# Second cross attention: keys laid out twice for one load, another order of the loads, queries made inside the loop

**Profiler page.** One profiled execution on the slowest core, in us unless ns is written; L12 is line 12 of the kernel. 1 busy time (PEld: TensorE's weight loads), 2 busy tenths in 40 slices (PEclk: granted clock), 3 DMA queues, 4 the chain that ended last, 5 costly groups with the idle time before them and its releaser, 6 DMA issues.

```text
span 519.3 us, 8536 instructions
## 1 busy us (share of the span) xinstructions
PE 436.3 (84%) x3313; PEld 343.7 (66%) x3313; DVE 356.1 (69%) x860; ACT 211.0 (41%) x427; POOL 101.8 (20%) x104
## 2 busy tenths in 40 slices
PE   1999899999999993317789665999998897989996
PEld 0887788888888881104334343777776554789995
DVE  5584989877766426898611575788886586676663
ACT  3553523415322011133000285787874043237661
POOL 4145088550000000000100232344420100000000
PEclk9999999999999997558799977899999998999999
DMA  8970200000001009970611899437606200008820
GB/s 274 353 198 1 81 1 2 0 1 0 2 1 52 30 0 351 377 244 1 242 30 54 172 367 264 89 81 165 163 1 232 94 1 1 0 1 273 304 75 22
DMA packets 38330, 59.75 MB, mean 115 GB/s; under 512 B 1144, under 2 KB 31368, under 8 KB 38288
## 3 DMA queue, kind: packets, MB, share of 16 engines
q1 hardware_dynamic: 38288, 59.18, 37.1%
HBM read 58.92 MB, written 0.26 MB: 114 GB/s over the span
## 4 chain that ended last, share of the span: by engine, by line
PE 68%; DVE 14%; issue 7%; SPq 4%; DMA 3%; ACT 3%; POOL 1%; POOLq 0%; DVEq 0%; ACTq 0%
PE bank L1684 11%; PE scores L1647 9%; PE scores L1989 5%; PE scores L2173 5%; PE bank L2019 3%; PE scores L2004 2%; PE scores L1666 2%; PE bank L2004 2%; DMA sb_xnt<-in_ctxt 2%; PE scores L2191 2%; PE scores L1542 2%; SPq L384 2%; PE bank L2191 2%; PE scores L1579 2%; PE scores L1921 1%
## 5 line engine op out<-in xcount | busy, mean ns | idle before, releaser
L575 POOL TENSOR_TENSOR sb_kd<-sb_xnt,sb_kd 64x1024 fp32r<-64x1024 f32 x16 | 38.0, 2380 | 49.7 <-ACT sb_kd L749 49.6
L768 ACT ACTIVATE sb_prob<-sb_prob,sb_nmax 128x1024 f32<-128x1024 f32 x32 | 36.7, 1148 | 17.3 <-DVE sb_nmax L1335 17.1
L1647 PE MATMUL scores<-sb_cols_hi,sb_qs 128*128 128x512 f32 x128 | 40.1, 415 | 1.1 <-ACT sb_prob L667 1.1
L519 POOL TENSOR_TENSOR sb_rstd<-sb_var,sb_half 128x2 f32<-128x2 f32 x8 | 5.6, 704 | 179.8 <-DVE sb_var L877 179.7
L665 ACT ACTIVATE sb_prob<-scores,sb_nmax 128x1024 f32<-128x1024 f32 x16 | 17.8, 1112 | 56.5 <-DVE sb_nmax L983 56.5
L1333 DVE CUSTOM_DVE_ANT_0 sb_prob<-scores,sb_maskb 128x1024 f32<-128x1024 f32 x32 | 38.9, 1214 | 0.0
L1542 PE MATMUL scores<-sb_identb 128*128 128x512 bf16 x97 | 25.6, 427 | 12.8 <-DVE sb_pt L1230 12.8
L977 DVE TENSOR_REDUCE sb_mx<-scores 128x1 f32<-128x1024 f32 x16 | 19.6, 1224 | 17.6 <-PE scores L1652 17.5
L1684 PE MATMUL bank<-sb_pt,sb_ctx 128*128 128x256 f32 x128 | 29.0, 379 | 0.0
L2004 PE MATMUL scores<-sb_ident,sb_prob 128*128 128x128 f32 x128 | 20.5, 286 | 9.4 <-ACT sb_pt L741 5.6
L1542 PEld LDWEIGHTS scores<-sb_identb 128*128 128x128 bf16 x97 | 10.5, 110 | 26.8 <-issue 18.4
(11 more groups left out here) (500 smaller groups left out, 1181.1 us busy)
## 6 DMA issues: line engine op xcount, KB each, us to landing
sb_xnt<-in_ctxt SPq DMA_DIRECT2D x16, 512.0 KB, 6.8
sb_ctx<-in_ctx SPq DMA_DIRECT2D x6, 1024.0 KB, 11.3
sb_ring<-in_w1b SPq DMA_DIRECT2D x4, 1024.0 KB, 9.6
sb_ring<-in_w2b SPq DMA_DIRECT2D x4, 1024.0 KB, 10.2
sb_wA<-in_w1b SPq DMA_DIRECT2D x4, 1024.0 KB, 5.3
sb_wA<-in_w2b SPq DMA_DIRECT2D x4, 1024.0 KB, 8.1
sb_ring<-in_w2a SPq DMA_DIRECT2D x3, 1024.0 KB, 7.6
sb_ring<-in_w1a SPq DMA_DIRECT2D x2, 1024.0 KB, 7.4
```

The lines of the kernel that those rows point to most:

```text
L575: pool.tensor_tensor(kd[N:P, n % HALVES, :], kraw[N:P, n // 2 % 2, n % 2, :], kd[N:P, n % HALVES, :].bitcast(F32), ALU.subtract).then_inc( ...
L768: act.activation(smd[:, k % 2, :], smd[:, k % 2, :], ACT.Exp, bias=nmax[:, k:k + 1], scale=1.0 / 16.0, accum_out=sums[:, k, 0:1]).then_inc ...
L1647: mm(bk(j), qs[k % 2][:, part, c, :], columns[:, c, j * 512:(j + 1) * 512], start=n == 0, stop=n == 3 * KC - 1)
```

**Old kernel.**

| what | value |
|---|---|
| time, median of 3 runs | 520.44 us |
| profiled execution, its own time | 521.04 us |
| its span | 519.3 us |
| TensorE busy | 436.3 us (84%) |
| VectorE busy | 356.1 us (69%) |
| ScalarE busy | 211.0 us (41%) |
| GpSimd busy | 101.8 us (20%) |
| GpSimd L575, the rest of the keys | 16 of 2,380 ns |
| VectorE L1333, mask and maximum | 32 of 1,214 ns |
| VectorE L1317, rest of the queries (4 instructions for one quarter) | 1.65 us |
| ScalarE table load ahead of the first exponential, at 307.09 us | 1.28 us |
| granted TensorE clock, 296 to 308 / 308 to 322 / 322 to 330 / 330 to 391 us | 0.72 / 0.86 / 0.61 / 1.00 |
| DMA rate, the same stretches | 329 / 302 / 79 / 105 GB/s |

**Reference program.**

```python
def _L1_xattn_ref(q, k, v, mask, Wq, Wk, Wv, Wo, bo):
    qh = jnp.einsum('nqhd,ed->nqhe', q.reshape(4, 64, 16, 16), Wq)
    kh = jnp.einsum('nkhd,ed->nkhe', k.reshape(4, 1024, 16, 16), Wk)
    vh = jnp.einsum('nkhd,ed->nkhe', v.reshape(4, 1024, 16, 16), Wv)
    energy = jnp.einsum('nqhd,nkhd->nhqk', qh, kh)
    energy = jnp.where(mask == 0, jnp.float32(-1e+20), energy)
    attention = jax.nn.softmax(energy / jnp.float32(256 ** 0.5), axis=3)
    out = jnp.einsum('nhqk,nkhd->nqhd', attention, vh)
    return out.reshape(4, 64, 256) @ Wo.T + bo

x = x + _L0_ffn_ref(_layernorm(x, axis=-1), ...)
x = x + _L1_xattn_ref(_layernorm(x, axis=-1), ctx_1024, ctx_1024, mask, ...)
```

**Patch.** The key input is laid out on the host with its rows doubled (`keys`), so that one DMA fills all 128 partitions where two filled 64 each. The first key load and the first context load are issued once the hidden products of the experts are done (`h_psum`), the others in another order, with the loads of the two experts (`load_expert`) between later key loads. The high parts of the first two key tiles are made ahead of the Gelu, an exponential of one column follows the Gelu, and GpSimd makes two key rests, then waits for the root and the output of the layer norm before the third. Two query quarters are made ahead of the loop on each engine and two inside it, and their PSUM banks are 6, 7, 6, 7.

```diff
--- before.py
+++ after.py
@@ -56,7 +56,7 @@
 CAP = P
 KD_AHEAD = 3
 KEYS_VECTOR = 6
-DQ_BANKS = (6, 7, 4, 5)
+DQ_BANKS = (6, 7, 6, 7)
 HALVES = 4
 PTD = 8
 MASKED = -1e20
@@ -407,12 +407,9 @@
 
             def load_keys_d(n):
 
-                b, g = divmod(n, G)
                 if n >= 2:
                     sp.wait_ge(sem["kd_lo"], 2 * (n - 1))
-                src = ctxt_in[b][g * P:(g + 1) * P, :].rearrange("(s p) n -> p s n", s=2)
-                for i in range(2):
-                    sp.dma_start(kraw[i * N:(i + 1) * N, n % 2, :, :], src).then_inc(sem[f"ctxt{n % 2}"], 16)
+                sp.dma_start(kraw[:, n % 2, :, :], ctxt_in[n]).then_inc(sem[f"ctxt{n % 2}"], 16)
 
             def load_ctx_d(b):
 
@@ -421,18 +418,21 @@
                 sp.dma_start(ctx(b % 2)[:, :, :], ctx_in[b].rearrange("(k p) c -> p k c", p=P)).then_inc(sem[f"ctx{b % 2}"], 16)
 
 
+            sp.wait_ge(sem["h_psum"], 4)
+            load_keys_d(0)
+            load_ctx_d(0)
+
             sp.wait_ge(sem["eo_psum"], 2)
-            load_keys_d(0)
             load_keys_d(1)
-            load_ctx_d(0)
+            load_keys_d(2)
             load_ctx_d(1)
-
-            for n in range(E, E + 2):
-                load_expert(n)
-
-            for n in range(2, 7):
-                load_keys_d(n)
+            load_keys_d(3)
+            load_expert(E)
+            load_keys_d(4)
+            load_expert(E + 1)
+            load_keys_d(5)
             load_ctx_d(2)
+            load_keys_d(6)
             load_keys_d(7)
             load_ctx_d(3)
             sp.wait_ge(sem["sd_psum"], TILES_D)
@@ -565,12 +565,17 @@
 
             pool.wait_ge(sem["s_ready"], TILES_A)
             pool.memset(arena_q[:, 3072:4096], 0.0).then_inc(sem["zeroed"], 1)
-            for n in range(2, 6):
+            for n in range(2, 5):
                 norm_root(n)
 
-
-            pool.wait_ge(sem["rstd_ready"], 6)
+            pool.wait_ge(sem["rstd_ready"], 5)
             for n in range(TILES_D // 2):
+                if n == 2:
+
+                    pool.wait_ge(sem["kd_lo"], 2)
+                    norm_root(5)
+                    pool.wait_ge(sem["rstd_ready"], 6)
+                    pool.wait_ge(sem["norm_out"], 3)
                 pool.wait_ge(sem["kd_hi"], n + 1)
                 pool.tensor_tensor(kd[N:P, n % HALVES, :], kraw[N:P, n // 2 % 2, n % 2, :], kd[N:P, n % HALVES, :].bitcast(F32),
                                    ALU.subtract).then_inc(sem["kd_lo"], 1)
@@ -729,35 +734,42 @@
                 for n in range(2):
                     act.wait_ge(sem["h_psum"], 2 * q + n + 1)
                     act.activation(hs[:, q, n * 512:(n + 1) * 512], bk(2 * q + n), ACT.Gelu).then_inc(sem["h_done"], 1)
+
+            def ptd_evac(k):
+
+                act.wait_ge(sem["ptd_psum"], 2 * k + 1)
+                if k >= PTD:
+
+                    act.wait_ge(sem["sd_used"], PAIRS * (k // PAIRS - 1))
+                act.activation(ptd[k % PTD][:, 0:4, :].rearrange("p a n -> p (a n)"), bk(4), ACT.Copy).then_inc(sem["ptd_lo"], 1)
+
+            def keys_hi(n):
+
+                act.wait_ge(sem[f"ctxt{n // 2 % 2}"], 16 * (n // 4 + 1))
+                if n >= HALVES:
+
+                    act.wait_ge(sem["sd_psum"], 2 * (n - HALVES + 1))
+                act.activation(kd[:, n % HALVES, :], kraw[:, n // 2 % 2, n % 2, :], ACT.Copy).then_inc(sem["kd_hi"], 1)
+
+
+            for n in range(2):
+                keys_hi(n)
             act.wait_ge(sem["z_in"], 1)
             act.activation(xl[:, :, :], xa[:, :, :], ACT.Gelu).then_inc(sem["z_done"], 1)
 
-            def ptd_evac(k):
-
-                act.wait_ge(sem["ptd_psum"], 2 * k + 1)
-                if k >= PTD:
-
-                    act.wait_ge(sem["sd_used"], PAIRS * (k // PAIRS - 1))
-                act.activation(ptd[k % PTD][:, 0:4, :].rearrange("p a n -> p (a n)"), bk(4), ACT.Copy).then_inc(sem["ptd_lo"], 1)
-
-            def keys_hi(n):
-
-                act.wait_ge(sem[f"ctxt{n // 2 % 2}"], 32 * (n // 4 + 1))
-                if n >= HALVES:
-
-                    act.wait_ge(sem["sd_psum"], 2 * (n - HALVES + 1))
-                act.activation(kd[:, n % HALVES, :], kraw[:, n // 2 % 2, n % 2, :], ACT.Copy).then_inc(sem["kd_hi"], 1)
-
-
-            for n in range(KD_AHEAD):
-                keys_hi(n)
-            for half in range(HALVES):
+            act.activation(tiny[:, 14:15], ones[:, 0:1], ACT.Exp)
+            keys_hi(2)
+
+            def queries_d(half):
+
                 act.wait_ge(sem["qf_psum"], half + 1)
                 for h in range(HG // 2):
                     ins = act.activation(qd_hi[:, half, :, h, :], bk(DQ_BANKS[half])[:, 0:T * P].rearrange("p (b n) -> p b n", b=B),
                                          ACT.Copy, scale=block4[:, h:h + 1])
                 ins.then_inc(sem["qd_hi"], 1)
 
+            queries_d(0)
+            queries_d(1)
             for k in range(TILES_D + 2):
                 if k >= 2:
                     ptd_evac(k - 2)
@@ -767,6 +779,8 @@
                     act.wait_ge(sem["sm_ready"], k + 1)
                     act.activation(smd[:, k % 2, :], smd[:, k % 2, :], ACT.Exp, bias=nmax[:, k:k + 1], scale=1.0 / 16.0,
                                    accum_out=sums[:, k, 0:1]).then_inc(sem["expd_done"], 1)
+                if k < 2:
+                    queries_d(2 + k)
 
 
             act.wait_ge(sem["qe_psum"], 2)
@@ -1319,7 +1333,6 @@
                 ins.then_inc(sem["qd_lo"], 1)
 
             queries(0)
-            queries(1)
 
             def max_d(k):
 
@@ -1366,9 +1379,8 @@
                     ptd_evac(k - 2)
                 if k < TILES_D:
                     max_d(k)
-                if k == 0:
-                    queries(2)
-                    queries(3)
+                if k < HALVES - 1:
+                    queries(k + 1)
                 if k >= 4 and k % PAIRS == 0:
                     inverse_sums(k // PAIRS - 1)
                 if k >= 10 and k % PAIRS == 2:
@@ -1971,9 +1983,17 @@
 
             keep_clock(bk(0), 20)
             turn_x(xl, 3)
-            for half in range(HALVES):
+
+            def queries_d(half):
+
                 g, i = divmod(half, 2)
+                if half >= 2:
+
+                    pe.wait_ge(sem["qd_lo"], half - 1)
                 mm(bk(DQ_BANKS[half])[:, 0:T * P], gbd[:, i, :], xt[:, g, :], start=True, stop=True).then_inc(sem["qf_psum"], 1)
+
+            queries_d(0)
+            queries_d(1)
 
             def scores_d(k):
 
@@ -1993,9 +2013,6 @@
             def turn_d(k):
 
                 pe.wait_ge(sem["expd_done"], k + 1)
-                if k == 0:
-
-                    pe.wait_ge(sem["qd_lo"], HALVES)
                 for j in range(2):
                     if k >= 1:
                         pe.wait_ge(sem[("ptd_lo", "ptd_hi")[j]], k)
@@ -2012,6 +2029,9 @@
                         pe.wait_ge(sem[f"ctx{b % 2}"], 16 * (b // 2 + 2))
                     pe.wait_ge(sem["ptd_lo"], PAIRS * (n + 1))
                     pe.wait_ge(sem["ptd_hi"], PAIRS * (n + 1))
+                    if n < 2:
+
+                        pe.wait_ge(sem["qd_lo"], n + 3)
                     if n >= 2:
                         pe.wait_ge(sem["od_done"], n - 1)
                 for q in (2 * part, 2 * part + 1):
@@ -2264,8 +2286,10 @@
     }
     x = a["x"].reshape(B * N, C)
     ctx = a["ctx_1024"]
+
+    keys = np.tile(ctx.transpose(0, 2, 1).reshape(B * G, 2, N, S).transpose(0, 2, 1, 3), (1, 2, 1, 1))
     arrays = {
-        "x": x, "ctx": ctx, "ctxt": ctx.transpose(0, 2, 1), "mask": a["mask_1x1xSxS2_ik1"][0, 0],
+        "x": x, "ctx": ctx, "ctxt": keys, "mask": a["mask_1x1xSxS2_ik1"][0, 0],
         "cols": np.concatenate([packed[n] for n in COLS], axis=1),
         "rows": np.concatenate([a["L0_xattn_bo"], a["L0_attn_b_proj"], a["L0_ffn_next_b"], a["L1_xattn_bo"]])[None, :],
         "erows": np.concatenate([a["L0_ffn_b1"], a["L0_ffn_b2"], a["L1_ffn_b2"]], axis=1),
```

More of the change, by code:

```diff
@@ L731, in _ @@
                     act.activation(hs[:, q, n * 512:(n + 1) * 512], bk(2 * q + n), ACT.Gelu).then_inc(sem["h_done"], 1)
-            act.wait_ge(sem["z_in"], 1)
-            act.activation(xl[:, :, :], xa[:, :, :], ACT.Gelu).then_inc(sem["z_done"], 1)
             def ptd_evac(k):
@@ L749, in keys_hi @@
                 act.activation(kd[:, n % HALVES, :], kraw[:, n // 2 % 2, n % 2, :], ACT.Copy).then_inc(sem["kd_hi"], 1)
-            for n in range(KD_AHEAD):
+            for n in range(2):
                 keys_hi(n)
-            for half in range(HALVES):
+            act.wait_ge(sem["z_in"], 1)
+            act.activation(xl[:, :, :], xa[:, :, :], ACT.Gelu).then_inc(sem["z_done"], 1)
+            act.activation(tiny[:, 14:15], ones[:, 0:1], ACT.Exp)
+            keys_hi(2)
+            def queries_d(half):
                 act.wait_ge(sem["qf_psum"], half + 1)
```

**Outcome.** New time over old: 0.9848, so faster.

The changed kernel took 513.51 us (median of 4 runs, 512.92 to 514.05); the kernel before took 520.12 us (median of 4, 519.41 to 523.72). The ratio is 0.9848 with a 95% interval of 0.981 to 0.9885: 6.6 us or 1.3% faster by the medians.

The account below looks back on a forecast made before the run. TensorE was taken to bound the loop's steady part, and ScalarE, held by the late third key load, its start. Savings of 2.0 + 7.0 = 9.0 us off 520.4, less about 0.5, gave 512 us, range 507 to 516.

Parts of the forecast that it names:

- the layer norm's two instructions being free of GpSimd: Ahead of the queries: with the third key rest moved behind, the pair drops from 2.76 toward 0.73 us, saving about 2.0 us.
- the end of the stall and the pace behind it: Loop, tiles 0 to 7: third key load ahead of experts, VectorE pace about 18 us instead of 25.0, saving about 7 us.
- the doubled keys move the same bytes in one DMA: Key loads: the doubled layout moves unchanged bytes in a single DMA, priced at nothing.
- a load queued behind two expert loads: Loop start: the third key load lands last, holding ScalarE; TensorE stands idle 5.56 us ahead of the turn of tile 3.
- GpSimd beside VectorE at the end of the experts: End of the experts: GpSimd now runs beside VectorE's work, part of a loss of about 0.5 us.
- a low clock in the queries: Queries: the clock may still fall there, part of the same loss of about 0.5 us.
- everything after the loop shifts by the same time: Behind the loop: all later work moves earlier with the loop's gain, with no further loss priced.
- The rival: Loop: a later key load stalls ScalarE once or twice for 5.56 us; two stalls give 523 us; chance of slower 0.04.

**Why the prediction held, and where its steps missed.**

The main cause of the measured 6.6 us is the end of a stall in the loop. In the kernel before, ScalarE, which takes its work in order, stood 5.5 us for the third key load, and TensorE stood idle 5.56 us with it and then ran at half clock. The loop from the scores of tile 0 to those of tile 7 took 25.0 us before and 18.9 after. With the new order of the loads put alone into the kernel before it took 18.1 us, and the kernel 515.9 us instead of 520.3; with the new layout of the keys alone it took 18.4 us, and the kernel 517.4 us. The second cause is GpSimd's key rests beside the two VectorE instructions that write the layer norm's output: in the changed kernel with only GpSimd's wait for the norm taken out these two took 2.85 us instead of 0.74, and the scores of tile 0 came 9.4 us behind their start instead of 6.3. That kernel took 516.5 us and the changed one 513.5, a difference that the times alone do not make certain.

Point by point:

- The forecast gave 2.0 us to the layer norm's two instructions being free of GpSimd: right, 2.76 to 0.74 us. The scores of tile 0 even came 2.9 us earlier, since TensorE's wait for the pair was shorter and it kept the full clock for the turn of x (0.66 us against 1.11) and the first query products. That the clock goes with such a wait was not in the sum.
- The forecast gave 7.0 us to the end of the stall and the pace behind it (25.0 to about 18 us): 6.0 us were measured, for the first tiles took 18.9 us. The chain of waits of the changed kernel runs through ScalarE there, through exponential, query quarter, key tile, exponential and query quarter from 305.1 to 311.3 us, and not through VectorE, to which the forecast gave the pace. Which engine it is depends on the clock: in the changed kernel with its key loads in two halves, where TensorE stayed at half clock until 310 us, the chain ran through VectorE for much of the way and the seven tiles took 20.6 us. The two errors of the sum cancel by luck: together 9.0 us were forecast and 9.0 measured at tile 7 (329.41 to 320.45).
- The forecast said that the doubled keys move the same bytes in one DMA, and priced that at nothing: wrong. The bytes are the same, but the rate doubles, 211 to 215 GB/s to 430, and with this alone the stall is gone. The sum did not suffer, for the order had already taken the stall out of it: the changed kernel with its key loads back in two halves took 514.4 us, no more than these runs can tell from its 513.5. The cause that the forecast named, a load queued behind two expert loads, was half of the story: it came late as well because it and the two key loads ahead ran at half rate.
- The forecast took off 0.5 us for GpSimd beside VectorE at the end of the experts and for a low clock in the queries: the first cost nothing that shows (the layer norm pair starts 0.1 us later than before), the second did come, with the scores of tile 0 at half clock (1.22 us for the first two matmuls, 0.73 before), and lies inside the 18.9 us.
- The forecast said that everything after the loop shifts by the same time: this step failed. Of the 9.0 us at tile 7, 8.4 were left at tile 8 and at the last tile, and 7.1 at the end of the span. The products of the spectral attention alone took 5.41 us instead of 3.72, at half clock where the kernel before had the full one. Nothing was taken off for the clock behind the loop, and this is most of the difference between the 512 us forecast and the 513.5 measured. It is also in part chance: the changed kernel with its key loads in two halves, and the one with all query quarters ahead of the loop in one of its two traces, had the full clock in these products.
- The rival, a later key load landing late and stalling the loop again, did not happen: the changed kernel has no wait for a key load in the loop.
- The forecast did not ask whether making query quarters inside the loop costs anything. With all four put back ahead of the loop the changed kernel took 510.0 us in one set of runs and 512.6 in another. Up to tile 7 the loop and the queries ahead of it are then only 0.3 us shorter. Of the other 4.5 us between the two spans, 0.8 stand ahead of the layer norm, 0.5 in the rest of the loop and 3.2 behind it, where the clock alone accounts for 3.4 us (1.7 in the products of the spectral attention, 1.7 in its output products).
- Three parts of the change have no run of their own: the first key load issued early, the high parts of the first keys ahead of the Gelu, and the table load (1.28 us) moved away from the first exponential. The first two let the first key rests lie ahead of the layer norm (they start at 282.9 us and take 4.7). Of the third the trace of before shows that little could be had: the first turn of probabilities, at 310.57 us, waited for VectorE's query rests and not for the exponential.

**What to carry to other kernels.**

Where an engine that works in order waits for a load, look at the rate of the loads while they hold the queue as well as at their place in it. Here DMA engines busy all the time at half the rate of their neighbours went with transfers over half of the partitions, and a second copy in memory was cheaper than two DMAs. Either cure may do the whole job, so test each alone before both are kept.

Before a short VectorE instruction on the critical path, see what GpSimd may start beside it, and give GpSimd its bulk work before or behind. And when a gain is carried to the end of a kernel, leave an allowance for TensorE's clock in the stages behind: here it took 1.7 us of 8.4 in work that nobody had changed. Compare kernels at the same piece of work in their traces, and not by a few total times: one kernel alone spread over 7 us here (508.4 to 515.6).

**What the runs showed of the hardware.**

- Key loads as two DMAs of 64 partitions moved 211 to 215 GB/s with the queue's time all taken, in pieces of 4 KB, and 221 GB/s in pieces of 8 KB; as one DMA over 128 partitions they moved 430 GB/s.
- A VectorE instruction of 0.41 us took 2.43 to 2.53 us where a GpSimd key rest of 2.34 us ran beside it. Two of them, 0.74 us together, took 2.76, 2.83 and 2.85 us where one of the two met a key rest, and 4.88 us where each met one.
- One and the same kernel fell into two groups more than 5 us apart, six executions at 508.4 to 510.2 us and four at 515.3 to 517.6, that go with the mean granted clock (0.950 to 0.951, and 0.932 to 0.937). Its two traces differ by 2.8 us already at the start of the layer norm (294.45 and 297.29 us). So with few executions a difference of 3 us between two kernels of this kind can be the clock's alone.
- The same 16 matmuls of the spectral attention took 3.72 us at the full clock and 5.41 us where it was half, with the same idle time of 0.78 us ahead of them.
